# Layer normalisation between two layers moved from a block of its own into the end of layer 0 and the start of layer 1, and one VectorE operation moved ahead of another

### What does this kernel compute?

```python
x = L0_attn_hidden_states
xn = _layernorm(x, axis=-1)
s = _L0_attn_ref(xn, ...)            # 32 heads of 16, ALiBi, causal
g = _silu(_L0_ffn_ref(xn, ...))      # dequantised gate, up and down, 1792 hidden
x = x + s * g
xn = _layernorm(x, axis=-1)
s = _L1_attn_ref(xn, ...)            # rotary embedding, 32 query heads on 8 key/value heads of 128
g = _silu(_L1_ffn_ref(xn, ...))      # xn @ (mean|W| * sign(W)).T + bias
x = x + s * g
```

### What does the change do?

The block between the layers is gone. Tiles 0 to 3 are gated, added and normalised in the closing slots of layer 0, where TensorE turns each of them in a bank of the plan; tiles 4 to 7 are added and normalised in layer 1, before and inside its first slot. Layer 0 also loads three weight units of layer 1 and splits them, into memory that its own heads' buffers leave free. In layer 1 the sizes and signs of the binary weight are taken by ScalarE's Abs and Sign instead of VectorE, and the loads come in another order. In every first slot of a pair `values_lo` stands ahead of the third query head's rotary products. `qT` and `kT` are two tensors each instead of one, and their zeroing is four memsets instead of two. Cut to its core:

```diff
+NORM_TURNS = ((NS + 1, 2), (NS + 2, 0), (NS + 2, 1), (NS + 2, 2))
...
+            if at in NORM_TURNS:
+                put_other(at, ("N", NORM_TURNS.index(at), 0, 0))
...
+        added_at = {t: s * 3 + p for s in range(NS, NS + 3) for p in range(3) for kind, g, t in done[s][p]
+                    if kind == "D" and g == NI // GI - 1}
+        assert sorted(added_at) == list(range(NT))
+        at_plus = lambda n, upto: {q: [t for t in range(upto) if added_at[t] + n == q] for q in range(3 * NS, 3 * NS + 12)}
+        SWISH, WEIGH, STATS, NORM = at_plus(1, NT), at_plus(2, 4), at_plus(3, 4), at_plus(4, 4)
...
@@ layer 0, SyncE @@
+                    for t in WEIGH.get(3 * s + p, ()):
+                        sp.wait_ge(summed1, t + 1)
+                        sp.dma_start(d["x1"][t * P:(t + 1) * P, :], x_in[:, t, :]).then_inc(x1_stored, 16)
+                if s == NS - 4:
+                    sp.wait_ge(s_done, NS - 4)
+                    for u in range(3):
+                        sp.dma_start(pre_raw[:, u, :], d["w1"][0, u, :, :]).then_inc(pre_loaded[u], 16)
+                if s == NS - 1:
+                    sp.wait_ge(gp_full, full_no["U", NI - 1, 1])
+                    sp.dma_start(x_in[:, :, :], d["x"][0:HALF, :].rearrange("(t p) n -> p t n", p=P)).then_inc(in_loaded[0], 16)
+                    sp.wait_ge(s_stored, 16 * 2 * SK)
+                    for b in range(2):
+                        sp.dma_start(s_in[:, b * SK:(b + 1) * SK, :], d["s0"][b, :, :, :]).then_inc(in_loaded[1 + b], 16)
+            sp.wait_ge(x1_stored, 16 * 4)
...
@@ layer 0, TensorE @@
+            def turn_norm(t):
+                out = bank(("N", t, 0))
+                pe.wait_ge(ln1.normed, t + 1)
+                ln1.pe_turn_into(pe, t, out).then_inc(ln1.turned, 1)
...
@@ layer 0, ScalarE @@
+            def swish1(t):
+                act.wait_ge(added, NT * (NI // GI - 1) + t + 1)
+                act.activation(facc[:, t, :], facc[:, t, :], ACT.Silu).then_inc(swished1, 1)
+
+            def pre_hi(u):
+                act.wait_ge(pre_loaded[u], 16)
+                act.wait_ge(s_done, NS - 4)
+                act.copy(w1_h[:, u, :], pre_raw[:, u, :]).then_inc(c_w_hi, 1)
...
@@ layer 0, VectorE @@
+            def weigh1(t):
+                dve.wait_ge(swished1, t + 1)
+                dve.wait_ge(in_loaded[1 + t // SK], 16)
+                dve.tensor_tensor(facc[:, t, :], facc[:, t, :], s_in[:, t, :], ALU.mult).then_inc(weighed1, 1)
...
+                        elif kind == "N":
+                            ln1.dve_lo(dve, a)
+                    for t in NORM.get(3 * s + p, ()):
+                        if t == 0:
+                            dve.wait_ge(deq_lo, len(JOBS))
+                        ln1.dve_norm(dve, t)
+                    for t in STATS.get(3 * s + p, ()):
+                        dve.wait_ge(summed1, t + 1)
+                        ln1.dve_stats(dve, t)
+                    for t in WEIGH.get(3 * s + p, ()):
+                        weigh1(t)
...
@@ layer 0, GpSimd @@
+                    for t in WEIGH.get(3 * s + p, ()):
+                        pool.wait_ge(weighed1, t + 1)
+                        pool.wait_ge(in_loaded[0], 16)
+                        pool.tensor_tensor(x_in[:, t, :], x_in[:, t, :], facc[:, t, :], ALU.add).then_inc(summed1, 1)
+                    for t in STATS.get(3 * s + p, ()):
+                        ln1.pool_rstd(pool, t)
+                    if s == NS - 1:
+                        pool.wait_ge(deq_lo, len(JOBS))
+                        pool.wait_ge(c_w_hi, p + 1)
+                        pool.tensor_tensor(w1_l[:, p, :], pre_raw[:, p, :], w1_h[:, p, :].bitcast(F32),
+                                           ALU.subtract).then_inc(c_w_lo, 1)
...
@@ layer 1, the order of TensorE's work @@
-        FIRST = [("k", 0), ("q", 0, 0), ("q", 0, 1), ("alpha",), ("v", 0), ("f", 0), ("f", 1)]
+        ORDER[0, 0] = [("tv", 0), ("q", 0, 2), ("ln", 2), ("q", 0, 3), "turn01", ("f", 2), "turn2", ("ln", 3), ("f", 3), "pv", None]
+        FIRST = [("k", 0), ("q", 0, 0), ("q", 0, 1), ("alpha",), ("v", 0), ("ln", 0), ("f", 0), ("f", 1), ("ln", 1)]
...
@@ layer 1, SyncE @@
+            for dst, src in ((cos, d["cos"]), (sin, d["sin"])):
                 sp.dma_start(dst[:, :], src).then_inc(const_loaded, 16)
+            sp.dma_start(causal[:, :], d["causal"]).then_inc(causal_loaded, 16)
+            sp.wait_ge(s_stored, 16 * 3 * SK)
+            sp.dma_start(gate[:, 4:4 + SK, :], d["s0"][2, :, :, :]).then_inc(s4_loaded[0], 16)
+            sp.dma_start(x4[:, :, :], d["x"][HALF:T, :].rearrange("(t p) n -> p t n", p=P)).then_inc(x4_loaded, 16)
+            load(3)
             for k in range(KT):
                 sp.dma_start(bin_w[:, k, :], d["w_bin"][k * P:(k + 1) * P, :]).then_inc(bin_loaded[k], 16)
-            load(2)
-            load(3)
+            sp.wait_ge(s_stored, 16 * 4 * SK)
+            sp.dma_start(gate[:, 4 + SK:4 + 2 * SK, :], d["s0"][3, :, :, :]).then_inc(s4_loaded[1], 16)
+            load(4)
             sp.dma_start(bias[:, :], d["bias"].partition_broadcast(P)).then_inc(bias_loaded, 16)
-            for n in range(4, len(LOADS)):
+            load(5)
+            for i in range(4):
+                sp.wait_ge(summed4, i + 1)
+                sp.dma_start(d["x1"][(4 + i) * P:(5 + i) * P, :], x4[:, i, :]).then_inc(x1_stored, 16)
+            for n in range(6, len(LOADS)):
...
@@ layer 1, ScalarE @@
-            for u in range(3):
-                split((0, u))
             rope_hi(("k", 0))
+            split((0, U_V))
+            for k in range(KT):
+                act.wait_ge(bin_loaded[k], 16)
+                act.activation(size[:, k, :], bin_w[:, k, :], ACT.Abs).then_inc(sized, 1)
+            rope_hi(("q", 0, 0))
+            for k in range(KT):
+                act.activation(sign[:, k, :], bin_w[:, k, :], ACT.Sign).then_inc(signed, 1)
+            rope_hi(("q", 0, 1))
             gp_in(act, ("alpha",))
             act.mul(alpha[:, :], held(("alpha",)), 1.0 / D).then_inc(alpha_set, 1)
-            split((0, U_V))
-            rope_hi(("q", 0, 0))
-            rope_hi(("q", 0, 1))
+            value_copy(0)
+            ln.act_hi(act, 0)
             split((0, 4))
             split((0, 5))
+            ln.act_hi(act, 1)
...
@@ layer 1, VectorE @@
+            def weigh(i):
+                dve.wait_ge(s4_loaded[i // SK], 16)
+                dve.tensor_tensor(acc[:, 4 + i, :], acc[:, 4 + i, :], gate[:, 4 + i, :], ALU.mult).then_inc(weighed4, 1)
+
+            def stats(i):
+                dve.wait_ge(summed4, i + 1)
+                ln.dve_stats(dve, i)
+
+            dve.wait_ge(const_loaded, 32)
             rope(("k", 0))
-            for k in range(KT):
-                dve.tensor_scalar(below[:, k, :], bin_w[:, k, :], 0.0, None, ALU.is_lt).then_inc(less, 1)
-                dve.wait_ge(less, k + 1)
-                dve.scalar_tensor_tensor(sign[:, k, :], bin_w[:, k, :], 0.0, below[:, k, :], ALU.is_gt, ALU.subtract).then_inc(signed, 1)
-                if k % 2:
-                    rope(("q", 0, k // 2))
+            weigh(0)
+            weigh(1)
+            rope(("q", 0, 0))
+            stats(0)
+            rope(("q", 0, 1))
+            ln.dve_norm(dve, 0)
+            weigh(2)
+            stats(1)
+            weigh(3)
+            ln.dve_norm(dve, 1)
+            stats(2)
             dve.wait_ge(alpha_set, 1)
+            ln.dve_lo(dve, 0)
             add(("f", 0))
+            ln.dve_norm(dve, 2)
             add(("f", 1))
+            stats(3)
+            ln.dve_lo(dve, 1)
+            ln.dve_norm(dve, 3)
+            dve.wait_ge(causal_loaded, 16)
             for s, (J, p) in enumerate(SLOTS):
-                order = [w for w in ORDER[J, p] if w not in ("turn01", "turn2", "pv")]
+                order = [w for w in ORDER[J, p] if w not in ("turn01", "turn2", "pv") and (w is None or w[0] != "ln")]
                 mask(s)
                 normalise(s, 0)
                 normalise(s, 1)
                 if p == 0:
+                    values_lo(J)
                     rope(order[1])
-                    values_lo(J)
+                    if s == 0:
+                        ln.dve_lo(dve, 2)
                     turned_lo(s, 0)
                     turned_lo(s, 1)
                     rope(order[2])
                     add(order[3])
                     turned_lo(s, 2)
+                    if s == 0:
+                        ln.dve_lo(dve, 3)
...
@@ layer 1, GpSimd @@
+            def join(i):
+                pool.wait_ge(weighed4, i + 1)
+                pool.wait_ge(x4_loaded, 16)
+                pool.tensor_tensor(x4[:, i, :], x4[:, i, :], acc[:, 4 + i, :], ALU.add).then_inc(summed4, 1)
+
             rope(("k", 0))
+            join(0)
+            join(1)
             split((0, U_V))
-            rope(("q", 0, 0))
-            rope(("q", 0, 1))
+            rope_add(("q", 0, 0))
+            ln.pool_rstd(pool, 0)
```

(67 more changed lines are left out.)

111 lines of the change are left out of this document (69 added, 42 removed).

### What does the profiler show before the change?

How to read it: one execution, slowest core, us unless ns; L and a number is a source line. 1 busy time by engine, 2 the same in 40 slices (tenths; PEclk the granted TensorE clock), 3 DMA queues, 4 the chain that set the end, 5 groups by cost and what they waited for, 6 DMA issues and landing times.

```text
span 1215.0 us, 19756 instructions
## 1 busy us (share of the span) xinstructions
PE 1126.3 (93%) x6680; PEld 922.1 (76%) x6680; DVE 856.0 (70%) x2383; ACT 562.9 (46%) x1413; POOL 579.9 (48%) x433
## 2 busy tenths in 40 slices
PE   7997899998999999269999999999999999999998
PEld 5785677876877877147788888788888888888886
DVE  7976676666667675666777677767676767676777
ACT  4435545454455452215544545445535454454343
POOL 5766755353546330444734543626436336355241
PEclk9999899999999999679999999999999999999999
DMA  7266554635444320530110300201102002011021
GB/s 261 86 197 194 166 174 118 186 88 139 144 135 139 106 70 1 207 128 18 53 36 1 87 1 19 70 1 53 35 1 81 8 18 70 2 44 44 1 88 70
DMA packets 47587, 101.37 MB, mean 83 GB/s; under 512 B 6016, under 2 KB 14848, under 8 KB 47488
## 3 DMA queue, kind: packets, MB, share of 16 engines
q1 hardware_dynamic: 47488, 100.11, 27.2%
HBM read 85.40 MB, written 14.68 MB: 82 GB/s over the span
## 4 chain that ended last, share of the span: by engine, by line
PE 33%; DVE 9%; ACT 6%; POOL 4%; issue 3%; DMA 2%; SPq 0%; DVEq 0%; ACTq 0%; POOLq 0%
PE c_gp L144 8%; PE c_gp L146 7%; PE c_gp L145 7%; ACT c_pr L1443 5%; DVE c_cross L1539 3%; PE c_gp L1383 3%; POOL c_w_l L1681 3%; PE c_s_ps L1356 2%; PE c_t_ps L1373 2%; DMA c_w_raw<-in_w 1%; DVE c_p_l L1578 1%; PE c_gp L1387 1%; DVE c_pr L1571 1%; POOL c_q_rot L1691 1%; DVE c_q_rot L1546 1%
## 5 line engine op out<-in xcount | busy, mean ns | idle before, releaser
L144 PE MATMUL c_gp<-xnT_h,c_w_h 128*128 128x512 f32 x384 | 156.1, 406 | 9.3 <-POOL c_w_l L1681 9.3
L146 PE MATMUL c_gp<-xnT_h,c_w_l 128*128 128x512 f32 x384 | 153.1, 399 | 0.0
L145 PE MATMUL c_gp<-xnT_l,c_w_h 128*128 128x512 f32 x384 | 153.0, 398 | 0.0
L1681 POOL TENSOR_TENSOR c_w_l<-c_w_raw,c_w_h 128x512 fp32r<-128x512 f32 x80 | 104.1, 1307 | 70.4 <-ACT c_w_h L1418 70.4
L1443 ACT ACTIVATE c_pr<-c_pr,c_negm 128x128 f32<-128x128 f32 (+1 forms) x256 | 113.0, 443 | 40.6 <-DVE c_negm L1561 40.5
L741 ACT ACTIVATE a_pr<-a_pr,a_negm 128x128 f32<-128x128 f32 (+1 forms) x256 | 98.9, 449 | 57.3 <-DVE a_negm L874 57.3
L1691 POOL TENSOR_TENSOR c_q_rot<-c_q_rot,c_cross 128x512 f32<-128x512 f32 x64 | 82.8, 1293 | 83.6 <-DVE c_q_rot L1546 83.5
L880 DVE TENSOR_TENSOR a_pT_l<-a_t_ps,a_pT_h 128x384 f16<-128x384 f32 x128 | 71.1, 555 | 60.9 <-ACT a_pT_h L747 58.5
L1539 DVE TENSOR_TENSOR c_cross<-c_gp,c_sin 64x512 f32<-64x512 f32 x160 | 110.2, 689 | 3.6
L144 PE MATMUL c_gp<-c_w_h,c_oT_h 128*128 128x512 f32 x256 | 105.1, 410 | 8.3 <-DVE c_v_l L1550 8.1
L1561 DVE CUSTOM_DVE_ANT_0 c_pr<-c_s_ps,c_causal 128x128 f32<-128x128 f32 (+1 forms) x256 | 73.8, 353 | 40.2 <-PE c_s_ps L1356 40.0
(11 more groups left out here) (175 smaller groups left out, 3116.2 us busy)
## 6 DMA issues: line engine op xcount, KB each, us to landing
c_w_raw<-in_w SPq DMA_DIRECT2D x80, 256.0 KB, 2.6
a_qT<-qs SPq DMA_DIRECT2D x64, 128.0 KB, 3.7
a_kT<-qs SPq DMA_DIRECT2D x64, 128.0 KB, 3.8
a_raw_z<-in_gu_z SPq DMA_DIRECT2D x14, 512.0 KB, 4.9
a_raw_w<-in_gu_w SPq DMA_DIRECT2D x14, 512.0 KB, 3.6
a_raw_s<-in_gu_s SPq DMA_DIRECT2D x14, 512.0 KB, 4.3
qs<-a_qs_h SPq DMA_DIRECT2D x16, 256.0 KB, 2.5
qs<-a_qs_l SPq DMA_DIRECT2D x16, 256.0 KB, 2.3
```

Source lines behind the costliest of these rows:

```text
L144: pe.matmul(out, lh, rh, start=(k == ks[0]), stop=False)
L145: pe.matmul(out, lh, rl, start=False, stop=False)
L146: last = pe.matmul(out, ll, rh, start=False, stop=(k == ks[-1]))
L1681: pool.tensor_tensor(w_l[:, u, :], w_raw[:, n % RAW, :], w_h[:, u, :].bitcast(F32), ALU.subtract).then_inc(w_lo, 1)
```

### How fast was the old version?

| | before |
|---|---|
| median of 3 runs | 1214.88 us (1213.05 to 1216.36) |
| profiled execution, its own time | 1217.24 us |
| its span | 1215.0 us, mean clock 0.977 |
| TensorE busy | 1126.3 us (93%) |
| VectorE, ScalarE, GpSimd busy | 856.0, 562.9, 579.9 us |
| first instruction of the block between the layers | 490.86 us |
| its last instruction ends | 521.48 us |
| first issue of layer 1 | 521.77 us |
| first projection of layer 1 | 526.32 us |
| pieces of the chain of waits there | issue 4.17 us at 537.13, split of a weight unit 1.73 us at 541.34 |
| first scores of layer 1 on that chain | 551.52 us |

### What did the forecast say?

TensorE was taken as nearly idle for 38.7 us between the layers, bounded by the block's VectorE and GpSimd passes. Terms 29 - 2 + 6 = 33 us off 1214.9 gave 1182 us, 8 in 10 between 1172 and 1193.

### Faster or slower?

Faster: a run takes 1.7% less time than it did.

| | before | changed |
|---|---|---|
| median of 4 runs | 1215.62 us (1213.05 to 1216.54) | 1195.59 us (1193.32 to 1196.87) |
| ratio to before | | 0.9833 (95%: 0.9819 to 0.9846) |
| span of the profiled execution | 1215.0 us | 1194.5 us |
| TensorE busy | 1126.3 us | 1125.6 us |
| first projection of layer 1 starts | 526.32 us | 500.74 us |

A forecast was written before the change was run, and what follows sets the result against it.

The forecast's parts named there:

- first projection of layer 1 earlier: Between the layers: layer 1's first projection starts near 497 instead of 526.3 us, 29 us less.
- from there to the first scores: Layer 1's start: 5 us of weight waits go, but later binary-weight sizes, VectorE's tiles and turns cost those and 2 more.
- first slot of layer 1: Layer 1, first to second scores: no term of its own in the sum.
- from the second scores to the last: Layer 1's steady part: waits for the low half of the turned values shrink, 7 us at most, 6 taken.
- The closing slots of layer 0: Layer 0's end: 12 us of VectorE work fit; four turns of 1.1 us and some waits add about 6 us.
- The order in the steady slots: Layer 1's steady part: turned values' low half comes 2.1 us earlier, against 8.1 us of TensorE waits; 6 us gained.
- What stands behind it is small: Layer 1's steady part: little follows the removed waits; rotary products come 0.7 us later, which nothing near is short of.

### Why was the prediction wrong?

Right were the direction and the main mechanism: TensorE stood nearly idle from 487.6 to 526.3 us, the removed block filled that gap, and the change closes most of it. The main cause of the 20.0 us (1195.59 against 1215.62 us, ratio 0.9833) is that gap: layer 1's first projection starts at 500.74 instead of 526.32 us, while the end of layer 0's scores stands at 463.1 in both traces. With the block gone and the order of the rotary products as before, the kernel took 1202.5 us against 1214.1, 11.6 less; with that order alone changed it took 1210.4 against 1215.0, 4.6 less. The remaining 3.8 us are partly the two together, 1.7 us by the traces, and for the rest most likely the spread of the runs.

By the marks of the two traces the sum comes to this:

| term | forecast | measured |
|---|---|---|
| first projection of layer 1 earlier | 29 | 25.6 |
| from there to the first scores | -2 | -1.7 |
| first slot of layer 1 | 0 | -7.5 |
| from the second scores to the last | 6 | 4.2 |
| sum | 33 | 20.5 |

- **First slot of layer 1, from its first scores to its second: the step that failed.** The prediction counted the added turns and tiles together with the stretch ahead of the first scores, and gave the slot behind them nothing, without a reason. It took 25.0 us where it had taken 17.5. Of the 7.5 us, 4.6 are idle time (6.0 against 1.4), about 2 are clock, and the two turns are the rest. The idle time is mainly one wait of 5.0 us of the fourth query projection, where the longest had been 1.4, for the low half of the turned values. There are three banks; with the turn of tile 6 between the third and the fourth projection, the fourth gets the bank of the turned values, which is free only after VectorE's masks, the exponentials and the normalising. Before, a gate tile behind the fourth projection and the first turns took that bank. With the turn of tile 6 moved behind these the slot took 21.7 us and the kernel 1191.9 us. The rest of the slot's loss, 4.2 us, stays with that edit: the two turns, and three waits of 1.4 to 1.6 us for VectorE, which in the changed kernel begins its masks 3.8 us after the first scores start where it had been 1.2. With nothing but the normalising of tile 7 moved behind the masks the 5.03 us wait fell to 3.47, so that VectorE's lateness has a share in it. The two were not tried together.
- **The closing slots of layer 0: a mis-sized term.** It was said that 12 us of VectorE's work fit beside TensorE's, and that layer 0 grows by 6 us to its last turn, 4.4 of them the four turns. It grew by 11.4: 7.4 us of waits where under 2 were counted, and 4.0 us more of busy time, of which the turns are 2.9. The busy shares were read rightly (28 of 47.6 us), but a chain of product, addition, statistics, inverse deviation and normalising runs through three engines for each tile, and their streams are in order: three waits of 3.67, 2.63 and 1.15 us came, and the clock was 0.50 from 485.3 to 492.1 us. With GpSimd's inverse deviation ahead of its additions the stretch was 1.3 us shorter, so that place was only a part of the chain.
- **From the first projection to the first scores: near in size, in part by luck.** The forecast let 5 us of waits for weights go and gave back 7. In the pair of traces 1.7 us were lost, but the wait for a weight that went was 3.09 us (at 543.21 us, ahead of the value projection), so the work that was moved there cost 4.8 us and not 7. One wait of 4.51 us came, for the sizes of the binary weight, and in it the clock fell to half from 512.6 to 519.4 us, so that their eight matmuls took 6.42 us. The pair is not exact here: with nothing changed but the order of the rotary products further on, this stretch took 23.9 us instead of 25.0, and in four variants of the changed kernel that leave it alone 27.1 to 27.5 instead of 26.8, so the loss lies between 1.7 and 3.6 us. The reason given for the sizes, that they stand behind 1.5 MB of other loads, is not all of it: with their loads put first the kernel took 1196.0 us, no better, because ScalarE splits the value weight ahead of them and waited 5.3 us for that.
- **The order in the steady slots: a mis-sized term.** Of 8.1 us of waits, 6 were counted as gain; 4.1 came with the changed order alone, and 3.0 with the block gone as well. All 8.1 went, but the waits for the probabilities' low half rose from 1.4 to 4.6 us, those for the rotary products from 2.1 to 3.2, and 0.7 us of a third kind came. "What stands behind it is small" was read off a list in which these were hidden by the wait ahead of them.
- The range, 1172 to 1193 us, was too narrow for what the terms rested on: two of the four took it that moved work finds room wherever the busy share leaves it.

### What carries over to other kernels?

When work is moved under a busy engine, its share of idle time on the helping engines says that it fits, not when it is done: follow one piece of it through every in-order stream, and see what each use of a shared bank has to wait for once a new user is put between two old ones. In a rotation of banks, one given to a short transpose shifts every later user by one. In the first slot one wait of 5 us cost more than three of 1.5 us, since the clock fell in the one and not at the three; splitting a wait can be worth as much as shortening it, though the next section has a place where the pieces did not keep the clock up.

### What did the runs show of the hardware?

**Waits and the clock.** In the first slot of layer 1 the granted clock fell to 0.50 (1.2 GHz) inside one idle stretch of 5.03 us (533.7 to 538.7) and stayed there from 536.5 to 543.3 us, in which matmuls of 512 columns followed each other at 0.43 us instead of 0.23:

```profile
536.50:543.30 6.80, 4.61 (x11) 3.64 (x12) 4.58 (x10) 1.03 (x3) 1.28 (x1) 0.50 0.00 0
```

With the turn of tile 6 moved behind the fourth projection and the first turns, so with nearly the same work, and 4.4 us of idle time in three pieces with matmuls between them, the clock stayed at 1.00 (2.4 GHz) through the slot, and it was 1.7 us shorter than its idle time explains. The Trainium skill, "TensorE: Matmul & The Clock Gate", section "What's actually happening", says that the throttled state is the default and that activity releases it; the traces agree, 0.50 from inside the long wait and 1.00 around the short ones.

A similar pair stands ahead of the first scores. In the kernel before, a wait of 3.09 us ended at 543.2 us and the clock was at 0.50 from 543.8 to 547.2; with only the rotary order further on changed, the same wait was 2.80 us and no fall followed, and the whole stretch from the first projection was 1.15 us shorter.

That waits come in pieces is not enough. With GpSimd's inverse deviation moved ahead in layer 0's closing slots, TensorE waited 1.58, 2.88 and 0.99 us there with 0.63 and 0.66 us of turns between, and the clock fell at 482.9 us, inside the second:

```profile
480.05 0.63 PE L126 MATMUL a_gp<-ident,a_xn 128*128 128x128 f32 x4 [1.58 <-DVE a_xn L114]
483.55 0.66 PE L658 MATMUL a_gp<-ident,a_o_sb 128*128 128x128 f32 x2 [2.88 <-DVE a_o_sb L958]
485.20 1.09 PE L126 MATMUL a_gp<-ident,a_xn 128*128 128x128 f32 x4 [0.99 <-DVE a_xn L114]
```

```profile
482.90:489.70 6.80, 5.16 (x17) 4.13 (x18) 5.68 (x13) 1.50 (x3) 2.08 (x3) 0.50 0.10 39
```

**VectorE beside GpSimd.** The normalising of a tile took 0.55 us for tile 4 and 1.50 to 1.60 us for tiles 5 to 7, and one of the products 1.77 where another took 0.68. In the timeline of the changed kernel the long ones are those beside a GpSimd operation on a whole tile, while the row of 0.55 us begins 0.18 us ahead of one; VectorE, and below it GpSimd:

```profile
515.33 0.55 DVE L114 TENSOR_SCALAR c_gate<-c_x,c_mv,c_rs 128x512 f32<-128x512 f32 x1 [0.95 <-POOL c_rs L108]
515.79 1.77 DVE L1691 TENSOR_TENSOR sums<-sums,c_gate 128x512 f32<-128x512 f32 x1
...
520.91 1.50 DVE L114 TENSOR_SCALAR c_gate<-c_x,c_mv,c_rs 128x512 f32<-128x512 f32 x1 [1.68 <-POOL c_rs L108]
522.33 0.68 DVE L100 BATCH_NORM_STATS2 c_st<-c_x 128x6 f32<-128x512 f32 x1
...
526.02 1.60 DVE L114 TENSOR_SCALAR c_gate<-c_x,c_mv,c_rs 128x512 f32<-128x512 f32 x1
...
529.89 1.50 DVE L114 TENSOR_SCALAR c_gate<-c_x,c_mv,c_rs 128x512 f32<-128x512 f32 x1
```

```profile
515.51 1.50 POOL L1791 TENSOR_TENSOR c_q_l<-c_q_rot,c_q_h 128x512 fp32r<-128x512 f32 x1 [0.22 <-ACT c_q_h L1485]
...
520.83 1.29 POOL L1791 TENSOR_TENSOR c_q_l<-c_q_rot,c_q_h 128x512 fp32r<-128x512 f32 x1
522.08 1.47 POOL L1802 TENSOR_TENSOR c_x<-c_x,sums 128x512 f32<-128x512 f32 x1
...
524.79 2.55 POOL L1774 TENSOR_TENSOR a_w_l<-c_w_raw,a_w_h 128x512 fp32r<-128x512 f32 x2 [0.73 <-ACT a_w_h L1480]
...
529.82 2.72 POOL L1797 TENSOR_TENSOR c_gate<-c_gate,c_bias 128x512 f32<-128x512 f32 x2
```

The statistics at 522.33, with one input, kept their 0.68 us beside GpSimd. The Trainium skill, "GPSIMD Engine Reference", section "1. Specifications", says that the two engines share their way to SBUF, and that VectorE's instructions with two SBUF inputs or in a two-port mode are the ones that contend. The rows agree for the product, which has two such inputs; the normalising has one whole tile as input, and no run here shows in which mode it ran. Against the 0.68 us a pass that the forecast counted, the three long normalisings (1.50, 1.60, 1.50) and the product (1.77) are about 3.7 us more of VectorE's time. The last of them stands directly ahead of the first masks. In how far this contention, and not the number of operations, makes VectorE late there was only read off the trace and not tried alone.
